# Attention and gated feed-forward on one Trainium2 chip: probabilities transposed by DMA instead of TensorE, scores computed two chunks ahead, and the chunks in another order

**Profile.** One profiled execution on the slowest core, in us unless ns is written; L12 is line 12 of the kernel. 1 busy time (PEld: TensorE's weight loads), 2 busy tenths in 40 slices (PEclk: granted clock), 3 DMA queues, 4 the chain that ended last, 5 costly groups with the idle time before them and its releaser, 6 DMA issues.

```text
span 1201.5 us, 18537 instructions; the slowest of 8 cores (1185.7 to 1201.5 us)
## 1 busy us (share of the span) xinstructions
PE 1161.7 (97%) x6264; PEld 616.8 (51%) x6264; DVE 594.2 (49%) x903; ACT 452.4 (38%) x737; POOL 276.3 (23%) x356
## 2 busy tenths in 40 slices
PE   7999999999999999999999999899999999989996
PEld 3444444444444454445545556788874444434442
DVE  4644444350111313455544666566566565377664
ACT  4533332230101221223232333466664553335663
POOL 0000000000000000111113334433323334269973
PEclk9999999999999999999999999999999999999998
DMA  7735553623000102346458537675636653836661
GB/s 189 195 103 156 136 164 108 182 71 97 1 36 1 48 18 76 102 135 185 149 175 269 187 112 254 179 210 166 179 115 178 193 173 123 256 112 229 212 244 70
DMA packets 105837, 173.87 MB, mean 145 GB/s; under 512 B 7952, under 2 KB 59408, under 8 KB 105744
## 3 DMA queue, kind: packets, MB, share of 16 engines
q1 hardware_dynamic: 98416, 147.00, 41.0%
q0 software_dynamic: 7328, 25.69, 6.1%
HBM read 108.18 MB, written 64.49 MB: 144 GB/s over the span
## 4 chain that ended last, share of the span: by engine, by line
PE 88%; DMA 4%; DVE 2%; POOL 2%; issue 1%; ACT 1%; SPq 1%; DVEq 0%; POOLq 0%; ACTq 0%
PE ps L622 24%; PE ps L624 24%; PE ps L623 24%; PE ps L779 2%; PE ps L782 2%; PE ps L780 2%; PE ps L783 2%; PE ps L784 2%; PE ps L781 2%; DMA TP<-ka 1%; PE ps L704 1%; PE ps L713 1%; DMA x<-Z 1%; DMA Z<-xtok 1%; DMA ka<-OUT 1%
## 5 line engine op out<-in xcount | busy, mean ns | idle before, releaser
L1008 DVE TENSOR_TENSOR OUT<-SN,ps 128x512 f32<-128x512 f32 x96 | 65.6, 683 | 130.5 <-PE ps L624 108.3
L554 POOL TENSOR_TENSOR SU<-TP 128x256 f32<-128x256 f32 x48 | 39.3, 820 | 195.8 <-DVE TP L958 147.2
L522 POOL DMA_DIRECT2D Z<-xtok x16 | 8.8, 553 | 300.1 <-PE ps L624 287.7
L1175 ACT ACTIVATE PROB<-ps,NEGM 128x512 f32<-128x512 f32 (+3 forms) x40 | 24.8, 624 | 135.4 <-DVE NEGM L910 135.4
L592 POOL DMA_DIRECT2D x1t<-XTS x32 | 24.5, 765 | 179.6 <-ACT XTS L1190 178.3
L1008 DVE TENSOR_TENSOR SN<-SN,ps 128x512 f32<-128x512 f32 x72 | 49.1, 682 | 14.4 <-PE ps L624 12.2
L569 POOL TENSOR_TENSOR X<-X,RR 128x512 f32<-128x512 f32 x31 | 48.5, 1576 | 14.7 <-DVE RR L1050 14.7
L813 DVE SCALAR_TENSOR_TENSOR PT<-PT,ps 128x512 bf16<-128x512 bf16 (+3 forms) x40 | 23.2, 602 | 54.2 <-ACT PT L1183 54.1
L907 DVE TENSOR_REDUCE MX<-ps 128x1 f32<-128x512 f32 (+3 forms) x40 | 24.5, 611 | 51.1 <-PE ps L624 48.4
L532 POOL TENSOR_TENSOR RS<-VE,NEGH 128x1 f32<-128x1 f32 x32 | 18.6, 581 | 109.2 <-DVE VE L929 106.9
L557 POOL TENSOR_TENSOR SU<-TP,SU 128x256 f32<-128x256 f32 x48 | 40.2, 837 | 7.8 <-POOL SU L556 1.3
(11 more groups left out here) (436 smaller groups left out, 3515.4 us busy)
## 6 DMA issues: line engine op xcount, KB each, us to landing
STG<-x1t SPq DMA_DIRECT2D x64, 256.5 KB, 4.8
STG<-x SPq DMA_DIRECT2D x56, 256.0 KB, 6.7
WA<-wc SPq DMA_DIRECT2D x28, 512.0 KB, 7.4
Z<-xtok POOLq DMA_DIRECT2D x16, 512.0 KB, 5.4
x<-Z POOLq DMA_DIRECT2D x16, 512.0 KB, 3.1
x1t<-XTS POOLq DMA_DIRECT2D x32, 256.0 KB, 4.0
ka<-OUT SPq DMA_DIRECT2D x32, 256.0 KB, 3.2
r<-OUT SPq DMA_DIRECT2D x32, 256.0 KB, 2.5
```

The lines of the kernel that those rows point to most:

```text
L554: step(gp.tensor_tensor(s1, a21, a22, op=ALU.add))
L1008: ve.tensor_tensor(out, a, ps, op=ALU.add).then_inc(count, 1)
L1175: sc.activation(out=PROB[:, g * 512:g * 512 + w], in_=PS[g][:, 0:w], func=AF.Exp, bias=NEGM, scale=1.0, accum_out=Z4[:, g:g + 1]).then_inc ...
```

**Old kernel.**

| what | before |
|---|---|
| time, median of 3 (lowest to highest) | 1205.43 us (1202.83 to 1206.71) |
| the profiled execution: time, span of its slowest core | 1203.1 us, 1201.5 us |
| spans of the 8 cores | 1185.7 to 1201.5 us |
| mean granted TensorE clock of the cores | 0.990 to 0.995 of full speed |
| TensorE (PE) busy | 1161.7 us, 97% of the span |
| VectorE (DVE) busy | 594.2 us, 49% |
| ScalarE (ACT) busy | 452.4 us, 38% |
| GpSimd (POOL) busy | 276.3 us, 23% |
| DMA queue q1 (SyncE's transfers), share of the 16 engines | 41.0% |

**Computes.**

```
K, V = split(x @ W.T)                                   # [2048, 1024] each
P    = softmax(causal(x @ K.T))                         # chunk q of 128 rows sees (q + 1) * 128 keys
x1   = layernorm(2 * x + P @ V)
prev = x1 shifted down by one token
xk   = mu_k * x1 + (1 - mu_k) * prev ;  xr the same with mu_r
out  = sigmoid(xr @ W_r.T) * (relu(xk @ W_k.T) ** 2 @ W_v.T)
y    = layernorm(x1 + out)
```

**Change tried.**

- `flip_p` is gone. ScalarE and VectorE split PROB, as it lies in SBUF, into a high and a low bf16 half of a tile PH. SyncE issues one `dma_start_transpose` for each of the 40 blocks, from PH to PT, SBUF to SBUF, with 128 partitions and up to 1,024 elements. TensorE waits for the landing of that DMA before it multiplies the block with V. There are three PT buffers for the blocks of the first eleven chunks that come, and two afterwards.
- Score blocks are issued further ahead (the table `SCORES`), with three sets of maximum and sum tiles.
- The chunks come in the order 15, 3, 14, 2, 13, 1, 0, 12, 11, ..., 4; the short ones have score banks of their own.
- Eleven of the twelve weight units are made in the projections, one in the attention, each place with a semaphore of its own. SBUF places of weights and activation sums move accordingly.
- The first two feed-forward products are started with three of their four parts before the last chunk's multiplication with V; the last chunk's two groups of `flip_x` come after the fifth product.
- Some adds at the end of the feed-forward are issued earlier (`early`) and the last one is split differently.

```diff
-ORDER = [15, 14, 13, 12, 11, 10, 9, 8, 7, 3, 6, 2, 5, 1, 4, 0]
+ORDER = [15, 3, 14, 2, 13, 1, 0, 12, 11, 10, 9, 8, 7, 6, 5, 4]
...
+    FIRST = [(15, 0), (15, 1), (15, 2), (15, 3), (3, 0)]
+    SCORES = {15: [(14, 0), (14, 1)], 3: [(14, 2), (14, 3), (2, 0)], 14: [(13, 0), (13, 1)],
+              2: [(13, 2), (13, 3), (1, 0), (0, 0)], 13: [(12, 0), (12, 1)], 1: [(12, 2), (12, 3)],
+              0: [(11, 0)], 12: [(11, 1), (11, 2)], LAST: []}
+    for q in range(11, LAST, -1):
+        SCORES[q] = [(q - 1, g) for g in range(G(q - 1))]
...
+        def turn(q, g):
+
+            k, w = first(q) + g, wid(q, g)
+            sy.wait_ge(v_pt, k + 1)
+            if OLDPT[k] is not None:
+                sy.wait_ge(pe_pv, OLDPT[k] + 1)
+            sy.dma_start_transpose(out=PT[PTI[k]][:, 0:2 * w].rearrange("p (c s) -> p c s", s=128),
+                                   in_=PH[PHI[k]][:, 0:2 * w]).then_inc(ld_pt[PTI[k]], 16)
...
+        for q in ORDER:
+            for g in range(G(q)):
+                if (q, g) == (13, 3):
+                    loads(*half("xq2", 5, 8))
+                elif (q, g) == (11, 2):
+                    loads(N["xq1a"][0] + 1, N["xq1b"][0] + 1)
+                    sy.wait_ge(pe_pv, first(12) + 4)
+                    load_half(0, 4, 0, ld_w[0])
+                elif (q, g) == (10, 2):
+                    loads(*half("xq1b", 1, 4))
+                turn(q, g)
...
-        def flip_p(q, g):
-            e = t_p(q, g)
-            te.wait_ge(a_exp, first(q) + g + 1)
-            bank_free(e)
-            for j in range(wid(q, g) // 128):
-                c = g * 512 + j * 128
-                mm = te.transpose(PS[4 + e % 2][:, j * 128:(j + 1) * 128], PROB[:, c:c + 128], IDN)
-            mm.then_inc(pe_t, 1)
...
-                te.wait_ge(v_pt, first(q) + g + 1)
-                pt = PT[(first(q) + g) % 2]
-                nj = wid(q, g) // 128
+                turned(te.wait_ge, first(q) + g)
+                pt = PT[PTI[first(q) + g]]
+                w = wid(q, g)
+                nj = w // 128
...
         for b in range(12):
             for u in range(2):
                 for k in ORDER_P:
-                    if b > 0 or u > 0 or k not in (1, 2):
-                        product(2 * b + u, k)
-                    if b == 0 and u == 0 and k in (6, 4):
-                        q = 4 if k == 6 else 0
-                        flip_x(q, 0)
-                        flip_x(q, 1)
+                    product(2 * b + u, k, (3,) if b == u == 0 and k in (1, 2) else (0, 1, 2, 3))
+                    if b == 0 and u == 0 and k == 5:
+                        flip_x(LAST, 0)
+                        flip_x(LAST, 1)
...
         def low_p_t(q, g):
             k, w = first(q) + g, wid(q, g)
             ve.wait_ge(a_pt, k + 1)
-            minus(PT[k % 2][:, 512:512 + w], PT[k % 2][:, 0:w],
-                  PS[4 + t_p(q, g) % 2][:, 0:w]).then_inc(v_pt, 1)
+            h = PH[PHI[k]]
+            minus(h[:, w:2 * w], h[:, 0:w], prob(q, g)).then_inc(v_pt, 1)
...
         def high_p_t(q, g):
             k, w = first(q) + g, wid(q, g)
-            sc.wait_ge(pe_t, t_p(q, g) + 1)
-            if k >= 2:
-                sc.wait_ge(pe_pv, k - 1)
-            sc.copy(PT[k % 2][:, 0:w], PS[4 + t_p(q, g) % 2][:, 0:w]).then_inc(a_pt, 1)
+            sc.wait_ge(a_exp, k + 1)
+            if OLDPH[k] is not None:
+                turned(sc.wait_ge, OLDPH[k])
+            if k == first(7):
+                sc.wait_ge(v_st, plain(N["xq1b"][1] - 1))
+            sc.copy(PH[PHI[k]][:, 0:w], prob(q, g)).then_inc(a_pt, 1)
```

More of the change, by code:

```diff
@@ L150, in build_program @@
     ld_t = [sem(f"ld_t{i}") for i in range(2)]
+    ld_pt = [sem(f"ld_pt{i}") for i in range(3)]
     st_o = [sem(f"st_o{i}") for i in range(3)]
@@ L244, in half @@
         return N[name][0] + a, N[name][0] + b
[L246 to L250, removed]
+    CASTS = {11: N["xq1a"], 10: N["xq1b"]}
+    MIXES = {ORDER[11 + x]: x for x in range(4)}
     def proj(ss):
@@ L272, in after, with ended, place, prob @@
         return ORDER[POS[q] + 1] if POS[q] < 15 else None
[L275 to L286, removed]
+    FIRST = [(15, 0), (15, 1), (15, 2), (15, 3), (3, 0)]
[4 more added lines that the diff above has]
+        SCORES[q] = [(q - 1, g) for g in range(G(q - 1))]
+    def ended(blocks):
+        return [c for c, g in blocks if g == G(c) - 1]
+    def place(q, g):
+        w = wid(q, g)
+        return PS[g][:, 0:w] if q > 3 else PS[5][:, 0:w] if q == 0 else PS[4][:, 0:w]
+    def prob(q, g):
+        w = wid(q, g)
+        return PROB[:, g * 512:g * 512 + w] if q > 3 else PROBS[:, 256:384] if q == 0 else PROBS[:, 0:w]
+    def there(q, g):
+        if q == 0:
+            return 2
+        p = before(q)
+        while p is not None and (G(p) <= g or (p > 3) != (q > 3)):
+            p = before(p)
+        return p
+    def stored(wait, units):
+        for u in units:
+            wait(st_w[UNIT_AT[u]], 32 * UNIT_AT[:u + 1].count(UNIT_AT[u]))
+    PTI, NPT, OLDPT, PHI, OLDPH, lastt, lasth = [], [], [], [], [], {}, {}
+    for k in range(40):
+        i = k % 3 if k < first(11) else k % 2
+        j = k % 2 if k < first(7) else 2
+        PTI.append(i)
+        OLDPT.append(lastt.get(i))
+        NPT.append(1 if OLDPT[k] is None else NPT[OLDPT[k]] + 1)
+        PHI.append(j)
+        OLDPH.append(lasth.get(j))
+        lastt[i], lasth[j] = k, k
+    def turned(wait, k):
+        wait(ld_pt[PTI[k]], 16 * NPT[k])
+    def at_once(q):
+        return 2 if q > 7 or q < 4 else 1
     def t_x(q, i):
-        return T_EV["x", q, i]
+        return 2 * POS[q] + i
+    def t_bank(q, i):
+        return PS[5] if q == 15 else PS[4 + i]
     def stage(n):
@@ L341, in pair_free @@
         elif x >= 4:
-            wait(pe_pv, first(4) + 2)
+            wait(pe_s, 40)
         elif x > 0:
             wait(v_ac, 2 * x)
+        else:
+            wait(v_pt, first(8) + 3)
     def sync_program(sy):
@@ L361, in load @@
                     sy.wait_ge(v_mx, old[2] + 1)
-                elif OLD[n] == N[f"u{old[2]}"][0]:
-                    store_unit(old[2])
+                else:
+                    sy.wait_ge(v_w, old[2] + 1)
             dst = STG[PLACE[n]] if CH[n][0] == "m" else STG[PLACE[n]][:, 0:512]
             sy.dma_start(out=dst, in_=CH[n][1]).then_inc(ld_st[PLACE[n]], 16)
+            if OLD[n] is not None and CH[OLD[n]][0] == "w" and OLD[n] + 1 == N[f"u{CH[OLD[n]][2]}"][1]:
+                store_unit(CH[OLD[n]][2])
         def load_half(s, m, h, done):
@@ L433, in sync_program @@
         sy.dma_start(out=MUK, in_=muk_d).then_inc(ld_c, 16)
-        for n in range(12, N["xq0"][1]):
+        for n in range(12, N["xq2"][0] + 5):
             load(n)
[L437 to L446, removed]
@@ new lines, in loads @@
+        def loads(a, b):
+            for n in range(a, b):
+                load(n)
+        for q in ORDER:
[9 more added lines that the diff above has]
+                turn(q, g)
+            if q == 0:
+                loads(N["u11"][0], N["xq1a"][0] + 1)
+            elif q == 11:
+                load_half(0, 4, 1, ld_w[0])
+            elif q == 10:
+                load_slot(0, 3, ld_w[0])
+            elif q == 9:
+                sy.wait_ge(pe_s, first(8) + 3)
+                load_slot(0, 0, ld_w[0])
+                for i in range(2):
+                    sy.wait_ge(st_xt[i], 16 * (POS[11] + 1))
+                sy.wait_ge(st_zero, 32)
+                load_unit(0)
+                load_unit(1)
+            elif q == 8:
+                load_slot(0, 1, ld_w[0])
+            elif q == 7:
+                load_unit(2)
+                load_slot(0, 5, ld_w[0])
+            elif q == 6:
+                load_unit(3)
+                stored(sy.wait_ge, range(12))
+                load_slot(0, 6, ld_wg)
+            elif q == 5:
+                load_slot(0, 2, ld_wg)
+                for i in range(2):
+                    sy.wait_ge(st_xt[i], 16 * (POS[7] + 1))
+                load_unit(4)
@@ L484, in store @@
                             sy.wait_ge(pe_m[3], 8)
+                        elif i == 10 and b == 2:
+                            for j in range(2):
+                                sy.wait_ge(st_x1[j], 16 * 8)
                         if i < 14:
                             load_half(s + 1, (0, 1, 4, 5, 3, 6, 2)[i // 2], i % 2, ld_w[s + 1])
-                    if b == 7 and 4 <= k < 7:
-                        load_rows(2 * k - 8)
-                        load_rows(2 * k - 7)
+                    if b == 7 and k == 5:
+                        load_rows(0)
+                        load_rows(1)
                 if s < 2:
                     store(4 * u)
-                    refill(y)
+                    if y > 4:
+                        refill(y)
                     store(4 * u + 1)
+                    if y == 4:
+                        refill(y)
                     store(4 * u + 2)
@@ L659, in tensor_program, with scores @@
```

(254 more changed lines are left out.)

223 lines of the change are left out of this document (100 added, 123 removed).

**Effect.** Change in run time: -3.0%.

The kernel after takes 1169.06 us (median of six runs; the lowest is 1166.58), against 1204.19 us for the kernel before in the same runs: a ratio of 0.9699, with a 95% interval of 0.9678 to 0.9721, or 36 us less (34 to 39). The profiled execution took 1169.0 us, and its slowest core 1167.4 us, against 1203.1 and 1201.5 before. In some runs the cores of one die show a lower clock; the ratios and intervals leave such runs out, the medians count them and are up to 2 us higher for it, and where half of the runs are of that kind the others are named one by one.

What follows compares the result with a forecast made beforehand. TensorE was taken to bound the attention, busy 363.0 of 369 us. 15.0 + 2.6 + 4 = 21.6 us, kept as 20 for new waits, took 1205.4 to 1185 us, 8 in 10 between 1172 and 1204.

Steps and rivals of the forecast that it cites:

- TensorE's 136 transposes of probabilities: Attention stage, bound by TensorE: taking away the 136 transposes of PROB, 0.11 us from one to the next, saves 15.0 us.
- the 6.9 us of waiting for the activation sums: TensorE's waits for activation sums: left in place, like the head and tail of the kernel, so no gain counted.
- 2.6 + 4 = 6.6 us: Wait for the first exponentials, 2.6 us, goes; of 6.8 us row transposes wait for the last chunks' normalisation, 4 go.
- The danger that was named: Attention: blocks taking 11 us in the shared DMA queue make it 72 us longer, about 1255 us; slower overall given 0.17.
- The guess that a few new waits would take 1.6 us of the sum: TensorE waiting for transposes that land late: of the 21.6 us sum, only 20 kept.
- the move of three weight units into the projections: Projections: three weight units moved in cost VectorE and ScalarE work but not TensorE; no time counted.

**Why the prediction was right in its direction and too small in its size.**

The change made the kernel 36 us faster (ratio 0.9699, 0.9678 to 0.9721; 1169.06 us); 20 us and 1185 us had been forecast, and the time lies below the forecast range of 1172 to 1204. The main cause of the gain is two things of nearly equal size, and a third behind them:

- **TensorE's 136 transposes of probabilities, gone: 13.6 us.** Forecast as 15.0 us, from the distance of 0.11 us between two of them and the fact that TensorE was busy in 363 of the stage's 369 us. With as many transposes of a constant put back, and nothing else changed, the kernel took 1182.62 us instead of 1169.06 (by the ratios to the kernel before 9 us, with an uncertainty of 2 to 16). This step was right in mechanism and size.
- **The burst of twelve 512 KB loads at the start of the last product stage, spread: 7 to 14 us.** The prediction left "the 6.9 us of waiting for the activation sums" in place, as no concern of the change. That is the step that failed: 3.9 of these 6.9 us were a wait in the last stage, which six moved pairs of loads took away. In the kernel before, these loads stood in SyncE's queue ahead of the activation loads, which then took 12.5 us to land and made TensorE wait 3.9 us. Spread in the kernel before alone, they gave a ratio of 0.9916 (0.9886 to 0.9947), 10 us, or 7 us by the slowest cores' spans (1201.5 and 1194.8 us); put back into one burst in the kernel after, they cost 11 to 14 us (1180.49 and 1183.25 us), with waits of 7.2 and 4.9 us; and on top of the transposes put back, 12.8 us (1182.62 to 1195.38).
- **The rest, 8 to 10 us (6 to 14):** what remains between the kernel before and the kernel after with the transposes and the burst both put back (ratio 0.9914). By the traces it is mostly the waits at the seam of attention and feed-forward and at the start of the attention: 1.9, 5.0 and 3.0 us near 730, 755 and 783 us, and 2.6 us near 366, with the slow clock behind them, none of which that kernel has. The prediction counted 2.6 + 4 = 6.6 us for these.

The second error runs through all the waits: each was priced at its length. On the slowest cores the waits behind the start fell from 19.8 to 7.7 us, 12.1 less. But a wait of some microseconds leaves TensorE at 1.2 GHz for a while: after the one of 3.9 us the matmuls started 0.43 us apart instead of 0.22 for 5.5 us, another 2.8 us. By the granted clock of the windows the kernel before lost 8.9 us to this and the kernel after 1.5. Put together, 15.0 for the transposes, 12.1 for the waits and up to 7.4 for the clock (some of it lies inside the waits and is counted twice) are at most 34.5 us. Between the two slowest spans (1201.5 and 1167.4) lie 34.1 us, of which 1.8 are an earlier start (first wait 8.9 and 7.1 us); that is no effect of the change, since this wait is 6.7 to 9.0 us on the cores before and 7.0 to 9.0 after. So 32.3 us are to be explained, and the sum fits them within what it counts twice.

The chip's slowest core sets the time, and this sharpened the effect: before, the eight cores had spans of 1185.7 to 1201.5 us, the slow half being those with the long wait near 1080 us (3.9 to 5.7 us, against 0.4 to 2.0 on the others) and with a start some 2 us later; after, 1157.3 to 1167.4.

The danger that was named, a transposing DMA so slow that the queue bounds the stage (over 9 us for each block), did not come: blocks land 4.2 us after their issue, and TensorE waited 5.5 us for three of the 40. The guess that a few new waits would take 1.6 us of the sum was too low by 4, and did not matter beside the rest.

It is shown that the gain at the seam, the passage from attention to feed-forward, needs neither TensorE's time for the transposes nor the spread loads. What does give it stays open. The order of the chunks is the likeliest, but argued only; the last chunk's row transposes, which come after the fifth product, and the DMA in place of the hand-overs from TensorE to ScalarE and VectorE were never taken away alone. In the kernel before with the loads spread, reordering the helpers' work at the seam, with TensorE's order left alone, moved the waits (5.0 us near 755 gone, 1.8 grown to 3.5 at 730, 1.8 to 4.4 near 780) and won nothing that can be told from the scatter (1194.25 and 1198.67 us, against 1197.02 without it). The new order of chunks by itself was not tried, since the places in SBUF are laid out for it. Nor was the move of three weight units into the projections; TensorE was busy without a gap from 100 to 366 us after it.

**What to carry to other kernels.**

Where TensorE is busy 97% of the time, two sums are to be made: the instructions taken off it, at the distance from one to the next, and every wait in its list, at its length plus the stretch at half clock behind it. Read the whole diff against that list of waits, the small hunks far from the headline too: moving six pairs of loads a few lines gave 7 to 14 us, where taking 136 instructions off the bounding engine gave 13.6. In an in-order DMA queue, put large loads that are needed late behind the small ones that feed the bounding engine.

**What the runs showed of the hardware that was not expected.**

- The 40 DMA transposes from SBUF to SBUF, 28 of them of 256 KB, land in 4.2 us (median), like plain loads of 256 KB (4.6 us), though the instruction holds SyncE's queue for 1.24 us where that of the activation loads holds it for 0.44.
- Waits of about 2 to 3 us are at times followed by half clock and at times not. In the kernel after, the slowest core's wait of 1.98 us was followed by it:

```profile
493.37 0.38 PE L876 MATMUL ps<-V3H,PT 128*128 128x512 bf16 x1 [1.98 <-DMA PT<-PH]
494.23 0.58 PE L880 MATMUL ps<-V3H,PT 128*128 128x512 bf16 x1
494.60 0.63 PE L881 MATMUL ps<-V3H,PT 128*128 128x512 bf16 x1
```

  Another core of that execution waited 2.21 us near 640 us and kept its full clock; a third waited 2.71 us there and was at half clock after it. In the kernel before, the wait of 2.6 us at the start of the attention, the same on every core, took the clock of 366 to 400 us to 0.95 on one core and left it at 1.00 on another.
